# Capacity experts on one Trainium2 core: token blocks finished one at a time, the next block's inverse deviation ahead of each scatter

## The chip, the cores and the metric

The kernel runs on one core of one Trainium2 chip, in one launch. The metric is the device time of that core in microseconds (us): the median of three runs of the whole program.

## The reference

Four layers follow each other on 8 x 512 tokens of 128 features, each with a residual and a layer norm behind it: attention with relative positions, a feed-forward layer of eight experts of which each token uses two, attention with a Gaussian bias, and a feed-forward layer of eight experts with a capacity. Only the last is touched. Cut to what matters:

```python
def _layernorm(x, axis=-1, eps=1e-05):
    m = jnp.mean(x, axis=axis, keepdims=True)
    v = jnp.var(x, axis=axis, keepdims=True)
    return (x - m) / jnp.sqrt(v + eps)

def _L1_ffn_ref(inputs, gate_w, w1, w2):
    E, F, CAP = 8, 512, 160
    tokens = inputs.reshape(-1, D)
    probs = jax.nn.softmax(tokens @ gate_w, axis=-1)
    expert_idx = jnp.argmax(probs, axis=-1)
    mask1 = jax.nn.one_hot(expert_idx, E, dtype=tokens.dtype)
    pos = (jnp.cumsum(mask1, axis=0) - 1.0).astype(jnp.int32)
    sec_mask = mask1[:, :, None] * jax.nn.one_hot(pos, CAP, dtype=tokens.dtype)
    expert_input = jnp.einsum('tec,td->ecd', sec_mask, tokens)
    h = jax.nn.relu(jnp.einsum('ecd,edf->ecf', expert_input, w1))
    expert_output = jnp.einsum('ecf,efd->ecd', h, w2)
    return jnp.einsum('tec,ecd->td', probs[:, :, None] * sec_mask, expert_output)

x = _layernorm(x + _L1_ffn_ref(x, gate_w, w1, w2), axis=-1)
```

Each expert takes its first 160 tokens; a token beyond that gets nothing from the layer and only its norm is left to do.

## The kernel before

The program is a chain of phases: set-up, relative attention, the two-of-eight experts, Gaussian attention (which also routes the tokens) and, last, `moe_capacity_phase`, the one that is changed. All five engines meet at a barrier between phases.

Ahead of the last phase GpSimd scatters each token's row to its expert's slot in a DRAM tensor, `slot_rows`, 1280 rows for 8 experts of 160 slots. Tokens over capacity were written to the output earlier. The last phase reads these rows back as ten blocks of 128 slots (`xe`, four loads), and then each engine runs its own program, written out by hand, with semaphores between them:

- TensorE transposes the rows (`rows_t`), computes an expert's hidden layer (`hidden`) and its transposed output (`output_t`), and turns a block of 128 slots back to rows in `y_ps` once the experts that it spans are done (`turn_output`, two buffers). ScalarE copies and applies the ReLU in between.
- VectorE first works out the token that each slot belongs to (`tokens`). Then for each block c, `finish(c)` makes the residual sum `y` from `y_ps`, its `bn_stats` and its `bn_aggr` (mean and variance, `mv`).
- The layer norm goes back and forth between two engines. VectorE adds epsilon (`variance`, tile `var`, semaphore `var_ready`), GpSimd raises it to the power -1/2 (`inverse_deviation`, tile `rstd`, semaphore `rstd_ready`), VectorE subtracts the mean and multiplies (`normalise`, tile `res`, semaphore `out_ready`), and GpSimd scatters the 128 rows to their tokens in the output with one indirect DMA a block (`scatter`).

Before the change this goes by `PAIRS1`: four pairs of blocks (0 and 1, ... 6 and 7), then block 8 and block 9 singly. For a pair, VectorE finishes both blocks, adds epsilon to both at once and waits for GpSimd; GpSimd takes the power of both, waits for VectorE's two normalised blocks, and issues two scatters. Only for the last two (single) blocks do both powers stand ahead of both scatters:

```python
            for i in range(len(PAIRS1) - 2):
                inverse_deviation(i)
                scatter(i)
```

The wait in `scatter` is carried by a register move (MOVE in the trace, of GpSimd's sequencer) that stands ahead of each indirect DMA. The phase ends when all ten scatters have landed.

Of the kernel before, what the change touches and what calls it, by code (L numbers as in the profile page):

```python
# [17 lines left out]
ALU = mybir.AluOpType  # L18
# [6 lines left out]
NT = B * S  # L25
# [2129 lines left out]
def moe_capacity_phase(nc, out, m):  # L2155

    with ExitStack() as ctx:
# [4 lines left out]
        CH = SLOTS1 // P  # L2163
# [4 lines left out]
        y = sb("c_y", [P, CH, D], F32)  # L2168
        res = sb("c_res", [P, CH, D], F32)
        st = sb("c_st", [P, CH, 6], F32)  # L2170
        mv = sb("c_mv", [P, CH, 2], F32)
        var, rstd = (sb(n, [P, CH], F32) for n in ("c_var", "c_rstd"))
        empty, tok = (sb(n, [P, CH], F32) for n in ("c_empty", "c_tok"))
        to_token = sb("c_to_token", [P, CH], U32)
# [5 lines left out]
        xt_mm, bank_out, h_mm, relu_done, y_mm, y_out, steps_done, tokens_done, out_ready, out_rows = (sem(n) for n in (  # L2180
            "xt_mm", "bank_out", "h_mm", "relu_done", "y_mm", "y_out", "steps", "tokens_done", "out_ready", "out_rows"))
        var_ready, rstd_ready, yt_mm = sem("var_ready"), sem("rstd_ready"), sem("yt_mm")
# [5 lines left out]

        last_of = [(P * (c + 1) - 1) // CAP for c in range(CH)]
        TURNS = [[c for c in range(CH) if last_of[c] == e] for e in range(E1)]  # L2190
        PAIRS1 = [(0, 2), (2, 4), (4, 6), (6, 8), (8, 9), (9, CH)]
        yt_ps = [xt_ps[k][:, 0:CAP] for k in range(2)]

        @block.sync
        def _(sp):
            sp.wait_ge(r.scattered, 16 * NCH)
            rows = r.slot_rows.rearrange("(t p) d -> p t d", p=P)
            for q, (c0, c1) in enumerate(LOADS):
                sp.dma_start(xe[:, c0:c1, :], rows[:, c0:c1, :]).then_inc(xe_in[q], 16)
# [71 lines left out]
        @block.vector  # L2271
        def _(dve):
            steps = Steps(dve, steps_done)

            def tokens(q):

                t = slice(*LOADS[q])
                dve.wait_ge(xe_in[q], 32)
                steps.step(nc.vector.tensor_scalar(empty[:, t], xe[:, t, D + 1], 0.0, OUT_OF_RANGE, ALU.is_equal, ALU.mult))
                steps.step(nc.vector.scalar_tensor_tensor(tok[:, t], xe[:, t, D + 1], -1.0, empty[:, t], ALU.add, ALU.add))  # L2280
                nc.vector.tensor_copy(to_token[:, t], tok[:, t]).then_inc(tokens_done, 1)

            def finish(c):
                dve.wait_ge(y_mm, c + 1)  # L2284
                nc.vector.scalar_tensor_tensor(y[:, c, :], y_ps[c % 2][:, 0:D], xe[:, c, D:D + 1], xe[:, c, 0:D],  # L2285
                                               ALU.mult, ALU.add).then_inc(y_out, 1)
                dve.wait_ge(y_out, c + 1)
                steps.step(nc.vector.bn_stats(st[:, c, :], y[:, c, :]))  # L2288
                steps.step(nc.vector.bn_aggr(mv[:, c, :], st[:, c, :]))  # L2289

            def variance(i):
                two = slice(*PAIRS1[i])
                nc.vector.tensor_tensor(var[:, two], mv[:, two, 1], m.eps[:, 0:PAIRS1[i][1] - PAIRS1[i][0]], ALU.add).then_inc(var_ready, 1)  # L2293

            def normalise(i):
                dve.wait_ge(rstd_ready, i + 1)
                for c in range(*PAIRS1[i]):
                    last = nc.vector.tensor_scalar(res[:, c, :], y[:, c, :], mv[:, c, 0:1], rstd[:, c:c + 1],  # L2298
                                                   ALU.subtract, ALU.mult)
                last.then_inc(out_ready, 1)  # L2300

            for q in range(4):
                tokens(q)
            for i, blocks in enumerate(PAIRS1):
                for c in range(*blocks):
                    finish(c)
                variance(i)
                if i < len(PAIRS1) - 2:
                    normalise(i)
            for i in range(len(PAIRS1) - 2, len(PAIRS1)):  # L2310
                normalise(i)

        @block.gpsimd
        def _(pool):
            out_flat = out.rearrange("b s d -> (b s) d")

            def inverse_deviation(i):
                two = slice(*PAIRS1[i])
                pool.wait_ge(var_ready, i + 1)  # L2319
                nc.gpsimd.tensor_tensor(rstd[:, two], var[:, two], m.mhalf[:, 0:PAIRS1[i][1] - PAIRS1[i][0]], ALU.pow).then_inc(rstd_ready, 1)  # L2320

            def scatter(i):
                pool.wait_ge(out_ready, i + 1)
                for c in range(*PAIRS1[i]):
                    nc.gpsimd.indirect_dma_start(out=out_flat, out_offset=bass.IndirectOffsetOnAxis(ap=to_token[:, c:c + 1], axis=0),  # L2325
                                                 in_=res[:, c, :], in_offset=None, bounds_check=NT - 1,
                                                 oob_is_err=False).then_inc(out_rows, 16)

            pool.wait_ge(tokens_done, 4)
            for i in range(len(PAIRS1) - 2):  # L2330
                inverse_deviation(i)
                scatter(i)
            for i in range(len(PAIRS1) - 2, len(PAIRS1)):
                inverse_deviation(i)
            for i in range(len(PAIRS1) - 2, len(PAIRS1)):
                scatter(i)
            pool.wait_ge(out_rows, 16 * CH)

# [11 lines left out]
def build(nc, io, out):  # L2351
    ctx = ExitStack()
    with ctx:
# [50 lines left out]
        with ExitStack() as c1:  # L2404
            gauss_memory(nc, c1, m)
            moe_top2_phase(nc, io, m)
            routing_memory(nc, c1, m)
            gauss_attention_phase(nc, io, out, m)
            moe_capacity_phase(nc, out, m)
# [27 lines left out]
```

## Time and profile before

| | us |
|---|---|
| Median of three runs | 1573.88 (1572.33 to 1574.44) |
| The profiled execution's own time | 1571.84 |
| Its span, first to last instruction | 1570.0 |
| Its mean granted TensorE clock | 0.968 of full |
| GpSimd busy, of the span | 831.0 |
| VectorE busy, of the span | 1129.1 |

The span is what the profile's rows add up to. The profiled execution took 1.84 us more than its span, which lies outside what the rows show. The last phase is the stretch from 1529.7 us of the span to its end. Shares of busy time over the whole span say nothing of it: it is 2.6% of the span, and it comes after everything else.

### The profile page before, as it was taken

To read this page: it belongs to the slowest core of one execution; us is meant where nothing else is said; L and a number is where in the kernel's file an instruction comes from. 1 tells how busy PE (TensorE), PEld (TensorE's weight loads), DVE (VectorE), ACT (ScalarE), POOL (GpSimd) and SP (SyncE) were. 2 spreads that over 40 slices of the span, in tenths; PEclk is the share of its full clock that TensorE was granted. 3 is DMA by queue.
4 is the path that set the end of the run, shared out by engine and by line. 5 is a ranking of instruction groups with operands and counts; after the bars stand their busy time and mean duration, and the time that the engine had idled before them with its cause. 6 is when DMAs were issued, how large, how long until landed. Compare 5 with 4: busy or idle time off the path is not lost. (4 is left out here: it accounts for less than half of the span.)

```text
span 1570.0 us, 37779 instructions
## 1 busy us (share of the span) xinstructions
PE 1412.7 (90%) x12163; PEld 804.4 (51%) x12163; DVE 1129.1 (72%) x2584; ACT 990.6 (63%) x2128; POOL 831.0 (53%) x1009
## 2 busy tenths in 40 slices
PE   5999999999999999999978999888888888887835
PEld 3666666666666666666646776522332332332215
DVE  5657666675766667676587888888888888888833
ACT  2666665666666666666647888747677677675722
POOL 4676777677677767767765445621222231231633
PEclk8999999999999999999989999979999999999968
DMA  6100000000010001001000000131111111111201
GB/s 196 30 22 22 27 23 20 20 27 20 20 27 20 20 22 26 20 20 27 20 18 2 0 0 5 44 83 45 45 34 39 42 34 47 39 32 56 57 8 34
DMA packets 74396, 50.83 MB, mean 32 GB/s; under 512 B 31099, under 2 KB 63728, under 8 KB 74192
## 3 DMA queue, kind: packets, MB, share of 16 engines
q1 hardware_dynamic: 71232, 45.70, 10.7%
q10 hardware_dynamic: 1760, 3.02, 0.6%
q0 software_dynamic: 1344, 1.33, 0.3%
q8 instruction: 35, 0.57, 0.2%
q14 instruction: 25, 0.20, 0.1%
HBM read 38.18 MB, written 13.28 MB: 33 GB/s over the span
## 5 line engine op out<-in xcount | busy, mean ns | idle before, releaser
L620 ACT ACTIVATE prob<-score_ps,nmax 128x512 f32<-128x512 f32 (+3 forms) x512 | 266.8, 528 | 149.6 <-DVE nmax L692 149.6
L692 DVE TENSOR_REDUCE nmax<-score_ps 128x1 f32<-128x512 f32 (+3 forms) x512 | 225.2, 482 | 184.5 <-PE score_ps L498 179.5
L1988 DVE TENSOR_REDUCE a_nm<-a_s 128x1 f16<-128x512 f32 x512 | 323.9, 686 | 41.6 <-PE a_s L1824 38.8
L1946 ACT ACTIVATE a_pt<-a_st 128x1024 f32<-128x1024 f32 x256 | 261.7, 1024 | 123.2 <-PE a_st L1828 122.5
L1824 PE MATMUL a_s<-a_kop,a_qop 64*128 64x512 f16 x512 | 184.9, 402 | 61.0 <-DVE a_nm L1988 54.4
L510 PE MATMUL pt_ps<-ident,prob 128*128 128x128 f32 x1280 | 182.8, 273 | 2.6 <-ACT pt L629 1.4
L629 ACT ACTIVATE pt<-pt_ps 128x512 f32<-128x512 f32 (+1 forms) x192 | 102.9, 536 | 123.7 <-PE pt_ps L510 123.7
L1828 PE MATMUL a_st<-a_qop,a_kop 64*128 64x512 f16 x512 | 174.9, 394 | 0.0
L1860 PE MATMUL a_pv<-a_pt,a_vaug 128*32 128x256 f32 x2048 | 166.0, 396 | 7.6 <-ACT a_pvs L1951 5.7
L817 POOL TENSOR_SCALAR_AFFINE_SELECT k_h<-k 64x512 f16<-64x512 f32 x130 | 80.7, 621 | 171.6 <-ACT k L653 159.1
L510 PEld LDWEIGHTS pt_ps<-ident,prob 128*128 128x128 f32 x1280 | 145.7, 141 | 35.2 <-ACT pt L629 1.6
L820 POOL TENSOR_TENSOR q_l<-q,q_h 128x512 f16<-128x512 f32 x130 | 150.5, 1158 | 10.8
L820 POOL TENSOR_TENSOR k_l<-k,k_h 64x512 f16<-64x512 f32 x130 | 150.4, 1157 | 10.8
L495 PE MATMUL score_ps<-k_h,q_h 128*128 128x512 f16 (+3 forms) x512 | 153.8, 300 | 0.6 <-POOL q_l L820 0.6
L497 PE MATMUL score_ps<-k_h,q_l 128*128 128x512 f16 (+3 forms) x512 | 153.9, 301 | 0.0
L496 PE MATMUL score_ps<-k_l,q_h 128*128 128x512 f16 (+3 forms) x512 | 153.9, 301 | 0.0
L522 PE MATMUL pv_ps<-pt,v 128*64 128x512 f32 (+3 forms) x1024 | 151.9, 439 | 0.0
L707 DVE COPY pt<-pt_ps 128x512 f32<-128x512 f32 (+1 forms) x192 | 114.8, 598 | 49.6 <-PE pt_ps L510 47.2
L1824 PEld LDWEIGHTS a_s<-a_kop,a_qop 64*128 64x128 f16 x512 | 42.1, 94 | 183.3 <-DVE a_nm L1988 145.7
L1255 POOL TENSOR_TENSOR hid_l<-hid,hid_h 128x512 f16<-128x512 f32 x65 | 75.7, 1165 | 81.9 <-ACT hid_h L1157 81.8
L712 DVE SCALAR_TENSOR_TENSOR q<-proj_ps,q_bias,q_mult 128x512 f32<-128x512 f32 x130 | 97.3, 748 | 29.1 <-PE proj_ps L466 28.8
L498 PE MATMUL score_ps<-causal,ident_bf 128*128 128x128 bf16 x512 | 112.5, 220 | 0.0
(389 smaller groups left out, 3118.6 us busy)
## 6 DMA issues: line engine op xcount, KB each, us to landing
r_bc<-r_parts SPq DMA_DIRECT2D x128, 128.0 KB, 2.8
a_qop<-q_parts SPq DMA_DIRECT2D x64, 64.0 KB, 1.9
a_kop<-k_parts SPq DMA_DIRECT2D x64, 64.0 KB, 1.9
e_w<-in_L_ffn_w_dram SPq DMA_DIRECT2D x16, 256.0 KB, 3.1
x_tok<-in_L_attn_input_dram SPq DMA_DIRECT2D x4, 512.0 KB, 13.3
r_parts<-rsum SPq DMA_DIRECT2D x128, 2.0 KB, 2.1
q_parts<-a_q_h SPq DMA_DIRECT2D x16, 128.0 KB, 2.3
k_parts<-a_k_h SPq DMA_DIRECT2D x16, 128.0 KB, 2.3
```

The lines of the kernel that those rows point to most:

```text
L495: nc.tensor.matmul(o, q_h[h][:, qs], m.k_h[h][:, 0:w], start=True, stop=False)
L496: nc.tensor.matmul(o, q_h[h][:, qs], m.k_l[h][:, 0:w], start=False, stop=False)
L497: nc.tensor.matmul(o, q_l[h][:, qs], m.k_h[h][:, 0:w], start=False, stop=False)
L510: mm = nc.tensor.transpose(pt_ps[use % 2][:, col + (c - j) * P:col + (c - j + 1) * P], prob[h][:, P_OFF[c] + j * P:P_OFF[c] + (j + 1) * P] ...
L620: ins = nc.scalar.activation(prob[h][:, P_OFF[c]:P_OFF[c] + w], score_ps[u][:, col:col + w], ACT.Exp, bias=nmax[h][:, c:c + 1], accum_out= ...
L692: ins = nc.vector.tensor_reduce(nmax[h][:, c:c + 1], score_ps[u][:, col:col + P * (c + 1)], AX.X, ALU.max, negate=True)
L820: return nc.gpsimd.tensor_tensor(lo, src, hi, ALU.subtract)
L1824: nc.tensor.matmul(s_ps[j][:, :], qop[tile_rows[j], t, g, c * P:(c + 1) * P], kop[tile_rows[j], t, g, :], start=True, stop=True).then_inc( ...
L1828: return nc.tensor.matmul(st_ps[t][:, j, :], kop[tile_rows[j], t, g, kc * P:(kc + 1) * P], qop[tile_rows[j], t, g, :], start=True, stop=True)
L1860: mm = nc.tensor.matmul(pv_ps[32 * hh:32 * hh + 32, cols], vaug[:, kc, G * g + hh, :], pt[kc % 2][hh // 2][:, hh % 2, cols], start=(kc == ...
L1946: nc.scalar.activation(pt[kc % 2][r][:, :, :], st_ps[r][:, :, :], ACT.Exp, scale=1.0 / SC).then_inc(exp_done[r], 1)
L1988: nc.vector.tensor_reduce(nm[g % 2][:, c, hh:hh + 1], s_ps[j][:, :], AX.X, ALU.max, negate=True).then_inc(max_done[j], 1)
```

## The change

`PAIRS1` goes. VectorE adds epsilon in `finish(c)`, one block at a time, and normalises block c - 1 only after it has finished block c. GpSimd takes the power of block 0, and from then on the power of block c stands ahead of the scatter of block c - 1. Ten powers of one column take the place of four of two columns and two of one; ten additions of epsilon take the place of six. Scatters and normalisations remain ten each, and each scatter now has a wait of its own.

```diff
-        PAIRS1 = [(0, 2), (2, 4), (4, 6), (6, 8), (8, 9), (9, CH)]
...
                 steps.step(nc.vector.bn_aggr(mv[:, c, :], st[:, c, :]))
-
-            def variance(i):
-                two = slice(*PAIRS1[i])
-                nc.vector.tensor_tensor(var[:, two], mv[:, two, 1], m.eps[:, 0:PAIRS1[i][1] - PAIRS1[i][0]], ALU.add).then_inc(var_ready, 1)
-
-            def normalise(i):
-                dve.wait_ge(rstd_ready, i + 1)
-                for c in range(*PAIRS1[i]):
-                    last = nc.vector.tensor_scalar(res[:, c, :], y[:, c, :], mv[:, c, 0:1], rstd[:, c:c + 1],
-                                                   ALU.subtract, ALU.mult)
-                last.then_inc(out_ready, 1)
+                nc.vector.tensor_tensor(var[:, c:c + 1], mv[:, c, 1:2], m.eps[:, 0:1], ALU.add).then_inc(var_ready, 1)
+
+            def normalise(c):
+                dve.wait_ge(rstd_ready, c + 1)
+                nc.vector.tensor_scalar(res[:, c, :], y[:, c, :], mv[:, c, 0:1], rstd[:, c:c + 1],
+                                        ALU.subtract, ALU.mult).then_inc(out_ready, 1)
...
-            for i, blocks in enumerate(PAIRS1):
-                for c in range(*blocks):
-                    finish(c)
-                variance(i)
-                if i < len(PAIRS1) - 2:
-                    normalise(i)
-            for i in range(len(PAIRS1) - 2, len(PAIRS1)):
-                normalise(i)
+            finish(0)
+            for c in range(1, CH):
+                finish(c)
+                normalise(c - 1)
+            normalise(CH - 1)
...
             pool.wait_ge(tokens_done, 4)
-            for i in range(len(PAIRS1) - 2):
-                inverse_deviation(i)
-                scatter(i)
-            for i in range(len(PAIRS1) - 2, len(PAIRS1)):
-                inverse_deviation(i)
-            for i in range(len(PAIRS1) - 2, len(PAIRS1)):
-                scatter(i)
+            inverse_deviation(0)
+            for c in range(1, CH):
+                inverse_deviation(c)
+                scatter(c - 1)
+            scatter(CH - 1)
             pool.wait_ge(out_rows, 16 * CH)
```

On GpSimd, in the last phase of the kernel before, from the first power on (L2320 is the power, L2325 the scatter; 128x2 is a power of two columns; the list ends with the last scatter of the third pair):

```order
L2320 TENSOR_TENSOR c_rstd<-c_var,mhalf 128x2 [waits c_var_ready,c_tokens_done]
L2325 DMA out_dram<-c_res,c_to_token 4096x128 [waits c_out_ready]
L2325 DMA out_dram<-c_res,c_to_token 4096x128
L2320 TENSOR_TENSOR c_rstd<-c_var,mhalf 128x2 [waits c_var_ready]
L2325 DMA out_dram<-c_res,c_to_token 4096x128 [waits c_out_ready]
L2325 DMA out_dram<-c_res,c_to_token 4096x128
```

On GpSimd at the same place of the changed kernel (L2310 is the power, L2314 the scatter):

```order
L2310 TENSOR_TENSOR c_rstd<-c_var,mhalf 128x1 [waits c_var_ready,c_tokens_done]
L2310 TENSOR_TENSOR c_rstd<-c_var,mhalf 128x1 [waits c_var_ready]
L2314 DMA out_dram<-c_res,c_to_token 4096x128 [waits c_out_ready]
L2310 TENSOR_TENSOR c_rstd<-c_var,mhalf 128x1 [waits c_var_ready]
L2314 DMA out_dram<-c_res,c_to_token 4096x128 [waits c_out_ready]
L2310 TENSOR_TENSOR c_rstd<-c_var,mhalf 128x1 [waits c_var_ready]
L2314 DMA out_dram<-c_res,c_to_token 4096x128 [waits c_out_ready]
```

A scatter now waits for a block whose power stood one scatter further up, where before it waited for blocks whose power stood directly ahead of it; in return a power stands ahead of every scatter but the last.

On VectorE, in the kernel before, the second pair from its first residual sum to the next pair's (L2285 the residual sum, L2288 and L2289 the statistics, L2293 epsilon, L2298 the normalisation):

```order
L2285 SCALAR_TENSOR_TENSOR c_y<-c_y_ps,c_xe 128x128 [waits c_y_mm]
L2288 BN_STATS c_st<-c_y 128x6 [waits c_y_out]
L2289 BN_AGGR c_mv<-c_st 128x2 [waits c_steps]
L2285 SCALAR_TENSOR_TENSOR c_y<-c_y_ps,c_xe 128x128 [waits c_y_mm,c_steps]
L2288 BN_STATS c_st<-c_y 128x6 [waits c_y_out]
L2289 BN_AGGR c_mv<-c_st 128x2 [waits c_steps]
L2293 TENSOR_TENSOR c_var<-c_mv,ln_eps 128x2 [waits c_steps]
L2298 TENSOR_SCALAR c_res<-c_y,c_mv,c_rstd 128x128 [waits c_rstd_ready]
L2298 TENSOR_SCALAR c_res<-c_y,c_mv,c_rstd 128x128
L2285 SCALAR_TENSOR_TENSOR c_y<-c_y_ps,c_xe 128x128 [waits c_y_mm]
```

On VectorE in the changed kernel, blocks 2 and 3 at the same place (L2284 the residual sum, L2289 epsilon, L2293 the normalisation):

```order
L2284 SCALAR_TENSOR_TENSOR c_y<-c_y_ps,c_xe 128x128 [waits c_y_mm]
L2287 BN_STATS c_st<-c_y 128x6 [waits c_y_out]
L2288 BN_AGGR c_mv<-c_st 128x2 [waits c_steps]
L2289 TENSOR_TENSOR c_var<-c_mv,ln_eps 128x1 [waits c_steps]
L2293 TENSOR_SCALAR c_res<-c_y,c_mv,c_rstd 128x128 [waits c_rstd_ready]
L2284 SCALAR_TENSOR_TENSOR c_y<-c_y_ps,c_xe 128x128 [waits c_y_mm]
L2287 BN_STATS c_st<-c_y 128x6 [waits c_y_out]
L2288 BN_AGGR c_mv<-c_st 128x2 [waits c_steps]
L2289 TENSOR_TENSOR c_var<-c_mv,ln_eps 128x1 [waits c_steps]
L2293 TENSOR_SCALAR c_res<-c_y,c_mv,c_rstd 128x128 [waits c_rstd_ready]
```

The normalisation that follows a block's epsilon is now that of the block before it, so VectorE waits for a power that was asked for one block earlier.

## Rows read from the trace of the kernel before

**Rows 1.** Chain of waits that ended last, second pair: start us, us, what.

```profile
1549.88 0.76 POOL c_rstd L2320
1550.66 0.62 DVE c_res L2298 x2
...
1551.30 0.03 POOLq L2325
1551.33 0.51 issue
1551.84 0.03 POOLq L2325
1551.87 0.20 issue
1552.07 1.03 POOL out_dram L2325
...
1553.41 0.97 POOL out_dram L2325
...
1554.39 0.74 POOL c_rstd L2320
```

**Rows 2.** GpSimd's timeline, last phase: start us, us, what, idle before and releaser.

```profile
1545.34 0.72 POOL L2320 TENSOR_TENSOR c_rstd<-c_var,mhalf 128x2 f32<-128x2 f32 x1 [18.56 <-DVE c_var L2293]
...
1563.40 1.11 POOL L2320 TENSOR_TENSOR c_rstd<-c_var,mhalf 128x1 f32<-128x1 f32 x2
1565.18 1.03 POOL L2325 DMA_INDIRECT out_dram<-c_res,c_to_token  x1 [0.67 <-DVE c_res L2298]
1566.52 0.97 POOL L2325 DMA_INDIRECT out_dram<-c_res,c_to_token  x1 [0.30 <-issue]
```

**Rows 3.** Instructions of the scatter's line, L2325: time from issue to landing.

```profile
DMA to landing us min/median/max: 2.2/2.3/3.4
```

**Rows 4.** TensorE's timeline in the last phase: blocks turned back to rows.

```profile
1548.28 0.38 PE L2232 MATMUL c_y_ps<-ident,c_y_t 128*128 128x128 f32 x2
...
1556.54 0.80 PE L2232 MATMUL c_y_ps<-ident,c_y_t 128*128 128x128 f32 x2 [0.40 <-ACT c_y_t L2255]
```

**Rows 5.** VectorE's timeline in the last phase.

```profile
1545.02 0.16 DVE L2293 TENSOR_TENSOR c_var<-c_mv,ln_eps 128x2 f32<-128x2 f32 x1
...
1549.60 0.16 DVE L2293 TENSOR_TENSOR c_var<-c_mv,ln_eps 128x2 f32<-128x2 f32 x1
...
1560.18 0.35 DVE L2285 SCALAR_TENSOR_TENSOR c_y<-c_y_ps,c_xe 128x128 f32<-128x128 f32 x1
...
1561.11 0.16 DVE L2293 TENSOR_TENSOR c_var<-c_mv,ln_eps 128x1 f32<-128x1 f32 x1
1561.19 0.34 DVE L2285 SCALAR_TENSOR_TENSOR c_y<-c_y_ps,c_xe 128x128 f32<-128x128 f32 x1
...
1564.03 0.34 DVE L2298 TENSOR_SCALAR c_res<-c_y,c_mv,c_rstd 128x128 f32<-128x128 f32 x1 [1.75 <-POOL c_rstd L2320]
```

**Rows 6.** GpSimd's timeline in the phase before, where scatters follow arithmetic.

```profile
1470.85 1.01 POOL L2122 TENSOR_TENSOR a_scale<-a_scale,mhalf 128x4 f32<-128x4 f32 x1
1472.04 1.04 POOL L2144 DMA_INDIRECT slot_rows<-x_rows,r_to_slot  x1 [0.18 <-issue]
...
1476.29 1.04 POOL L2144 DMA_INDIRECT slot_rows<-x_rows,r_to_slot  x1 [0.17 <-issue]
```

**Rows 7.** Instructions of the routing scatter's line, L2144: durations ns, first and last start.

```profile
L2144 POOLq MOVE  x32: 29/29/41, 1444.7 to 1522.7; - x32
L2144 POOL DMA_INDIRECT slot_rows<-x_rows,r_to_slot x32: 966/971/1217, 1445.6 to 1525.8; - x32
```

**Rows 8.** Groups of the last phase by line and shape: busy us, mean ns.

```profile
L2320 POOL TENSOR_TENSOR c_rstd<-c_var,mhalf 128x2 f32<-128x2 f32 x4 | 2.9, 737 | 18.6 <-DVE c_var L2293 18.6
L2320 POOL TENSOR_TENSOR c_rstd<-c_var,mhalf 128x1 f32<-128x1 f32 x2 | 1.1, 572 | 0.0
```

**Rows 9.** VectorE's timeline beside the first scatter of rows 6.

```profile
1472.28 1.11 DVE L123 TENSOR_SCALAR a_xn<-a_y,a_mv,a_rstd 128x128 f32<-128x128 f32 x4
```

More of the change, by code:

```diff
@@ L2315, in _, with inverse_deviation, scatter @@
             out_flat = out.rearrange("b s d -> (b s) d")
[L2317 to L2327, printed above, removed]
-            pool.wait_ge(tokens_done, 4)
-            for i in range(len(PAIRS1) - 2):
-                inverse_deviation(i)
-                scatter(i)
-            for i in range(len(PAIRS1) - 2, len(PAIRS1)):
-                inverse_deviation(i)
-            for i in range(len(PAIRS1) - 2, len(PAIRS1)):
-                scatter(i)
+            def inverse_deviation(c):
+                pool.wait_ge(var_ready, c + 1)
+                nc.gpsimd.tensor_tensor(rstd[:, c:c + 1], var[:, c:c + 1], m.mhalf[:, 0:1], ALU.pow).then_inc(rstd_ready, 1)
+            def scatter(c):
+                pool.wait_ge(out_ready, c + 1)
+                nc.gpsimd.indirect_dma_start(out=out_flat, out_offset=bass.IndirectOffsetOnAxis(ap=to_token[:, c:c + 1], axis=0),
+                                             in_=res[:, c, :], in_offset=None, bounds_check=NT - 1,
+                                             oob_is_err=False).then_inc(out_rows, 16)
+            pool.wait_ge(tokens_done, 4)
+            inverse_deviation(0)
[3 more added lines that the diff above has]
+            scatter(CH - 1)
             pool.wait_ge(out_rows, 16 * CH)
```

## The prediction

> **What bounds the kernel now.** I read the chain of waits that ended last, then the timelines of GpSimd, TensorE and VectorE in the last phase. The last phase runs alone at the end of the program, so whatever the phase loses or gains is lost or gained by the program; no later work can take it back. In the chain one pair of blocks goes round a single loop between two engines [rows 1]: the power of two columns 0.76 us, two normalisations on VectorE 0.62, then 0.80 from the end of the second normalisation (1551.27) to the start of the first scatter (1552.07), then scatters of 1.03 and 0.97 with 0.30 between them. The next power starts at 1554.39, 4.51 after the last one. The 0.80 is not work of GpSimd's engine: it is the sequencer's MOVE, which carries the wait, 0.51 until the next MOVE, and 0.20 more. For 1.4 us of each 4.51 GpSimd's engine has nothing to do, and VectorE, with 0.62 of normalising and two blocks to finish, has less work than GpSimd.
>
> The last pair, whose powers stand ahead of both scatters, shows what remains: powers at 1563.40, scatters at 1565.18 and 1566.52, the last one ending at 1567.49 [rows 2]. It lands 2.2 to 2.3 us after its issue as a rule, 3.4 at most [rows 3], and the span closes at 1570.0. That tail of 2.5 us behind the last scatter is the same in both kernels.
>
> TensorE is not what GpSimd waits for once the phase is under way. Blocks 3 and 4 are turned back to rows by 1548.66, the last two by 1557.34 [rows 4], when the kernel before has started its fifth scatter. Ahead of that it is: block 1's variance is ready at 1545.18 and block 3's at 1549.76, and both follow TensorE's turns closely [rows 4, 5].
>
> **The change part by part.** *Work on VectorE.* A block costs, from the start of the residual sum to the end of epsilon, 1560.18 to 1561.27, 1.09 us; the next operation starts 0.08 before that end, and a normalisation is 0.34 [rows 5]. The four more epsilons (0.16 each, 0.6 us in all) are VectorE's own, and it is idle for more than that; hidden. In all a block is 1.09 + 0.34 - 0.08 = 1.35 of VectorE, against 1.8 of GpSimd below, so VectorE does not become the bound.
>
> *The start.* Until block 3 the changed kernel goes at TensorE's pace. Block 3's variance comes at 1549.76 as before, since VectorE waited for TensorE there. VectorE then normalises block 2 from 1549.68 to 1550.02 (its power was asked for one block earlier), and GpSimd's power of block 3 runs from about 1549.92 (a power started 0.16 after its variance in [rows 2, 5]) to 1550.52. The scatter of block 2 may start 0.80 after its normalisation, 1550.82, and ends at 1551.86 (two periods of 1.83, below, from the first power's 1545.34 in rows 2 are over by then, so the scatters of blocks 0 and 1 don't stand in the way). Before, that scatter started at 1552.07 and ended at 1553.10.
>
> *The steady part.* From there GpSimd's engine alternates: power of block c, scatter of block c - 1. Each period is
>
> - 0.01 from the end of a scatter to the next power, as in rows 1 (1553.41 + 0.97 to 1554.39);
> - 0.60 for a power of one column behind a scatter: started at 1563.40, and VectorE, which follows a power by 0.03, started at 1564.03 [rows 2, 5]. The mean of the two such powers is 0.57, of the two-column ones 0.74 [rows 8]; the bounds are 0.55 and 0.74;
> - the gap from power to scatter, of which see below: 0.18;
> - 1.04 for a scatter behind arithmetic (0.97 behind another scatter, the lower bound) [rows 1, 6].
>
> That makes 1.83 us a block. Powers 4 to 9 with scatters 3 to 8 are six periods, 10.98; scatter 9 follows scatter 8 without a power, 0.30 + 0.97. The last scatter ends at 1551.86 + 10.98 + 1.27 = 1564.11, against 1567.49: **3.4 us less**.
>
> *The gap is the term on which it rests.* The kernel before has no scatter of this phase whose wait was over long before its turn; rows 2 print 0.67 for the last pair, but there the first normalisation ended at 1564.37, and 1564.37 + 0.80 is 1565.17: the sequencer's path, not the power, set that start. In the changed kernel the normalised block is ready 0.37 after its own power (0.03 + 0.34); with the sequencer's 0.80 the scatter could go 1.17 after that power, while the engine is busy with the scatter before it and the next power until 0.18 + 1.04 + 0.01 + 0.60 = 1.83. So the 0.80 has 0.8 us of cover, if the sequencer prepares a scatter while the engine is still at work. The phase before shows that it does: the routing scatters' last MOVE stands at 1522.7, the last of these scatters starts at 1525.8, and all 32 have a MOVE each [rows 7]. There a scatter behind a power, with no wait left, starts 0.18 after it, and behind another operation 0.17 [rows 6]. I take 0.18. If the cover is gone, the gap is up to 0.80; the step between two scatters, 0.30, is the nearest row between.
>
> *Contention.* Normalisations now run beside scatters, which they did not before. The row that bears on it has four normalisations of the same shape, 1472.28 to 1473.39 [rows 9], beside a scatter that took 1.04 [rows 6], no more than the 1.03 of one with VectorE idle [rows 2]. I charge nothing. The Trainium skill, page "SBUF — State Buffer", section "SBUF: two separate sides", states the opposite case: while VectorE runs an operation that takes both read ports, GpSimd cannot write the descriptors of its DMAs. By that rule a scatter would be held up for the length of a normalisation, and the trace does not agree here, by the two rows just named; rival 2 is what it would cost.
>
> *Supply and the other queues.* Block 4's variance is ready at about 1551.1 (1550.02 + 1.09), 0.8 before its power can start at 1551.87. For block 9 VectorE has to normalise block 7 first (power from 1557.36 to 1557.96, so 1558.3), and finishes block 9 by 1559.4; its power's turn is at 1561.0. SP, ScalarE and TensorE get nothing new. Behind GpSimd's waits stand only its own powers and scatters. More scatters are in flight at a time (one in 1.83 us against a landing of 2.3), but routing scatters follow each other by 1.3 us already (0.97 + 0.30).
>
> **The sum.** The profiled execution goes from 1571.84 to about 1568.4. It lies 2.0 below the median of the runs shown, 1573.88; from that median the same 3.4 gives 1570.5, which I predict. With the better bounds (power 0.55, scatter 0.97, gap 0.17) a period is 1.70 and the gain 4.2; with a gap of 0.30 it is 1.95 and the gain 2.7. So the likeliest case reaches from 1569.7 to 1571.2.
>
> **Rivals.**
>
> 1. *The sequencer does not prepare a scatter behind a power that has not run.* Then every scatter pays the 0.80 after the power, 2.45 a period. With a gap g the last scatter ends at 1562.73 + 7g (power 3 ends at 1550.52; a gap and 1.04 for scatter 2, six periods of 1.65 + g, and 1.27), so 0.80 gives 1568.3, **0.8 us slower** than before, 1574.7; it turns from gain to loss at a gap of 0.68. Rows 7 speak against it, but none of those scatters had a wait of its own between powers. 6%.
> 2. *Normalisations hold up scatters after all*: 0.34 on each of seven scatters is 2.4, gain 1.0, 1572.9. Rows 6 and 9 speak against it. 5%.
> 3. *The last landing gets longer* as scatters come closer: 3.4 instead of 2.3 [rows 3] on the last one costs 1.1, gain 2.3, 1571.6. One of ten scatters did it, in the middle. 6%.
> 4. *A loss outside the phase*, by another placing of the program's instructions: nothing in the profile speaks for it; 3.2 us or more would be needed to be seen as slower. 3%.
>
> My forecast has the remaining 80%.
>
> **How the numbers follow.** About 0.2%, 3.15 us here, is what a measurement of this kernel can tell from no change, and 3.4 is 0.22%: the mechanism can be right and the verdict still fall on either side. Of the 80%, with a gain of 2.7 to 4.2 and medians that vary by some tenths of a us, I give 52 to faster and 28 to within 0.2%. Rivals 1 to 3 are within 0.2% (17), rival 4 slower (3). The range takes in rivals 2 and 3 above, and below the gain of 4.2 with the spread of the runs before (their lowest is 1.55 under their median): 1568.4 to 1573.6.
>
> **What the profile after would show.** Right: in GpSimd's timeline ten powers of 0.55 to 0.60, each but the first followed by one scatter after 0.17 to 0.18, scatters 1.83 apart from block 2 on, the last one ending 3.4 earlier counted from the end of the loads, and no wait of GpSimd for a normalisation from block 3 on. Wrong: gaps near 0.67 or 0.80 (rival 1), scatters of 1.3 or more (rival 2), or GpSimd waiting for variances behind block 4, which would mean that supply and not GpSimd sets the pace. The forecast falls with the gap, above all.

## Result and profile after

The changed kernel takes 1568.88 us, the median of 18 runs (1567.06 to 1571.02), against 1572.26 (18 runs, 1569.85 to 1574.44) for the kernel before: a ratio of 0.9979, 95% interval 0.9973 to 0.9986. That is 0.21% or 3.4 us faster: the interval excludes no change, and the size is just over the 0.2% that the prediction took as the least that can be told. The forecast gain was 3.4 us; its absolute time, 1570.5, was 1.6 too high because it started from a median of three runs, 1573.88, that lies 1.6 above that of the longer series. The profiled executions go from 1571.84 to 1568.38 us, 3.46 less.

GpSimd's timeline of the last phase, changed kernel (columns as in [rows 2]; L2310 is the power, L2314 the scatter):

```profile
1546.18 1.04 POOL L2314 DMA_INDIRECT out_dram<-c_res,c_to_token  x1 [0.44 <-issue]
1547.44 0.59 POOL L2310 TENSOR_TENSOR c_rstd<-c_var,mhalf 128x1 f32<-128x1 f32 x1 [0.23 <-DVE c_var L2289]
...
1549.73 0.59 POOL L2310 TENSOR_TENSOR c_rstd<-c_var,mhalf 128x1 f32<-128x1 f32 x1 [0.27 <-DVE c_var L2289]
1550.70 1.03 POOL L2314 DMA_INDIRECT out_dram<-c_res,c_to_token  x1 [0.38 <-issue]
1551.77 0.58 POOL L2310 TENSOR_TENSOR c_rstd<-c_var,mhalf 128x1 f32<-128x1 f32 x1
1552.53 1.03 POOL L2314 DMA_INDIRECT out_dram<-c_res,c_to_token  x1 [0.18 <-issue]
1553.60 0.58 POOL L2310 TENSOR_TENSOR c_rstd<-c_var,mhalf 128x1 f32<-128x1 f32 x1
1554.36 1.03 POOL L2314 DMA_INDIRECT out_dram<-c_res,c_to_token  x1 [0.18 <-issue]
...
1561.70 1.03 POOL L2314 DMA_INDIRECT out_dram<-c_res,c_to_token  x1 [0.18 <-issue]
1563.04 0.97 POOL L2314 DMA_INDIRECT out_dram<-c_res,c_to_token  x1 [0.30 <-issue]
```

Up to the power at 1549.73 GpSimd waits for variances, as TensorE delivers the blocks. From the power at 1551.77 on a power stands behind each scatter and a scatter 0.18 behind each power, and scatters start 1.83 apart (one 1.86): 1552.53, 1554.36, ... 1561.70. The last one ends at 1564.01, against 1567.49 before [rows 2]; the forecast was 1564.11. Before, a pair went round in 4.51 [rows 1], 2.25 a block.

The chain of waits that ended last, same kernel, one period and the next power (columns as in [rows 1]):

```profile
1551.77 0.58 POOL c_rstd L2310
1552.35 0.18 issue
1552.53 0.32 POOL out_dram L2314
1552.85 0.74 issue
1553.60 0.58 POOL c_rstd L2310
```

VectorE is no longer in it. The normalisations (0.62) and the sequencer's 0.80 that [rows 1] had in every pair are gone; the 0.74 is no idle time of the engine, since the scatter's 1.03 runs on under it in the timeline.

VectorE's timeline, same kernel, the normalisations of blocks 3, 4 and 5 and what stands between them:

```profile
1550.81 0.34 DVE L2293 TENSOR_SCALAR c_res<-c_y,c_mv,c_rstd 128x128 f32<-128x128 f32 x1
...
1552.38 0.41 DVE L2293 TENSOR_SCALAR c_res<-c_y,c_mv,c_rstd 128x128 f32<-128x128 f32 x1 [0.23 <-POOL c_rstd L2310]
1553.23 0.35 DVE L2284 SCALAR_TENSOR_TENSOR c_y<-c_y_ps,c_xe 128x128 f32<-128x128 f32 x1 [0.44 <-PE c_y_ps L2231]
...
1554.23 0.38 DVE L2293 TENSOR_SCALAR c_res<-c_y,c_mv,c_rstd 128x128 f32<-128x128 f32 x1
```

The surprise stands here. A normalisation that starts 0.12 to 0.15 ahead of a scatter takes 0.38 to 0.41 instead of 0.34 [rows 5]; one that does not, like that at 1550.81, keeps 0.34.

The groups of the last phase by line and shape in the kernel after (columns as in [rows 8]), first the normalisations, then the powers:

```profile
L2293 DVE TENSOR_SCALAR c_res<-c_y,c_mv,c_rstd 128x128 f32<-128x128 f32 x10 | 3.8, 377 | 2.1 <-POOL c_rstd L2310 2.1
...
L2310 POOL TENSOR_TENSOR c_rstd<-c_var,mhalf 128x1 f32<-128x1 f32 x10 | 5.9, 586 | 17.9 <-DVE c_var L2289 17.7
```

The instructions of the scatter's line in the same kernel land as they did [rows 3], and none takes the 3.4 that one took before:

```profile
DMA to landing us min/median/max: 2.2/2.3/2.8
```

### The profile page after: what moved, and what is told of

It reads as the page before. It is cut to its first block and busy times, and to the rows that moved or that the text cites. A ratio compares the mean times of both kernels' runs of the same rounds, so it can differ in the third digit from the quotient of the medians.

```text
span 1566.6 us, 37783 instructions
## 1 busy us (share of the span) xinstructions
PE 1413.7 (90%) x12163; PEld 804.9 (51%) x12163; DVE 1129.5 (72%) x2588; ACT 990.2 (63%) x2128; POOL 833.1 (53%) x1013
```

## Experiments

Two kinds of comparison are used. Timed runs have a ratio and an interval. Where a run has one time only, the measure is the stretch from the start of TensorE's first `c_y_ps` to the end of the last scatter, which leaves out whatever differs ahead of it: **26.05 us before (1541.43 to 1567.48; the rounded figures of [rows 2] add up to 1567.49), 22.63 after (1541.38 to 1564.01)**, 3.42 less. All edits are to the changed kernel. The ratios below are not plain quotients of medians; those (before: 1571.87, 20 runs) are 1.0036, 0.9994 and 0.9964 for the three timed versions, in the order in which they come, each inside its interval. TensorE's timeline where the stretch starts, before and after:

```profile
1541.43 0.27 PE L2232 MATMUL c_y_ps<-ident,c_y_t 128*128 128x128 f32 x1
```

```profile
1541.38 0.27 PE L2231 MATMUL c_y_ps<-ident,c_y_t 128*128 128x128 f32 x1
```

**Theory.** The gain is the sequencer's 0.80 and the wait for VectorE, taken off the path because a power and a scatter of other blocks cover them. Rivals: smaller steps alone (single blocks) bring it; or the cover is not there or is thin; or a normalisation beside a scatter holds it up.

### Single blocks without the power ahead

```diff
             for c in range(1, CH):
-                inverse_deviation(c)
                 scatter(c - 1)
+                inverse_deviation(c)
```

> The changed kernel with two lines of GpSimd swapped: scatter c - 1 stands ahead of the power of block c, so blocks are single but no power stands ahead of a scatter that it does not belong to. My theory (the look-ahead makes the gain, because it covers the sequencer's 0.80 us and the normalisation): from block 1 on a period is power 0.58 + 0.03 + normalisation 0.4 + 0.80 + scatter 1.03 + 0.03 = 2.9 us instead of 1.83, the last scatter ends about 9 us later than in the changed kernel, so some 5.7 us slower than the kernel before (0.36%). Rival (the gain comes from finishing blocks singly, which lets the first scatter start early): within 1 us of the changed kernel, faster than before.

Measured: 1577.45 us (9 runs), ratio to the kernel before 1.0030 (1.0021 to 1.0040), slower; the stretch takes 31.34, 5.29 more than before. GpSimd's timeline of this kernel:

```profile
1553.00 1.03 POOL L2314 DMA_INDIRECT out_dram<-c_res,c_to_token  x1 [1.19 <-DVE c_res L2293]
1554.07 0.58 POOL L2310 TENSOR_TENSOR c_rstd<-c_var,mhalf 128x1 f32<-128x1 f32 x1
1555.83 1.03 POOL L2314 DMA_INDIRECT out_dram<-c_res,c_to_token  x1 [1.19 <-DVE c_res L2293]
```

A period is 2.83: power 0.58, 1.19 of idle time (the normalisation and the sequencer's path), scatter 1.03, 0.03. Finishing blocks singly is a loss by itself, since each block pays what a pair paid once. The order on GpSimd is what brings the gain.

### Pairs with the power ahead

VectorE adds epsilon for a pair and normalises one pair behind; on GpSimd:

```diff
-            for c in range(1, CH):
+            for c in range(2, CH, 2):
                 inverse_deviation(c)
+                scatter(c - 2)
                 scatter(c - 1)
+            scatter(CH - 2)
             scatter(CH - 1)
```

> Pairs of blocks as before, but the power of the next pair stands ahead of the two scatters of a pair, and VectorE normalises one pair behind. My theory (look-ahead is what counts): the period per pair is 0.74 + 0.18 + 1.03 + 0.30 + 0.97 + 0.03 = 3.25, cheaper than two of 1.83, but the first scatter has to wait for the second pair's variance (block 3, about 1549.7) and starts some 4.5 us later than in the changed kernel; the last scatter ends about 1.3 us later than in the changed kernel and 2.2 earlier than before: 1.9986 of before at most, that is 0.14% faster. Rival (single blocks make the gain): no faster than before, or slower by the late start of 3 us.

(The "1.9986 of before" in it is a slip for 0.9986.) Measured: 1570.97 us (11 runs), ratio 0.9993 (0.9984 to 1.0002), not told from no change; the stretch takes 24.12, 1.93 less than before. GpSimd's timeline:

```profile
1551.12 1.04 POOL L2318 DMA_INDIRECT out_dram<-c_res,c_to_token  x1 [0.30 <-issue]
...
1553.45 0.75 POOL L2314 TENSOR_TENSOR c_rstd<-c_var,mhalf 128x2 f32<-128x2 f32 x1
1554.38 1.04 POOL L2318 DMA_INDIRECT out_dram<-c_res,c_to_token  x1 [0.19 <-issue]
...
1556.71 0.73 POOL L2314 TENSOR_TENSOR c_rstd<-c_var,mhalf 128x2 f32<-128x2 f32 x1
```

A pair takes 3.26, 1.63 a block, less than the 1.83 of single blocks. But the first scatter starts 9.44 after the first `c_y_ps` (1541.68 in this trace) instead of 4.80 (1546.18 in the changed kernel), since two pairs have to be there first. So each half does its own work: the power ahead takes out the waits, single blocks let the row of scatters begin earlier. Together they give 3.42, the power ahead alone 1.93, single blocks alone a loss of 5.29. The timed ratio is smaller than the trace's 1.93, which is 0.12%, but its interval holds that.

### Copies on VectorE beside scatters

Three copies of no use, behind the normalisations of blocks 4, 6 and 8:

```diff
+            def beside():
+                nc.vector.tensor_copy(spare[:, :], xe_t[:, 0:8 * P])
...
                 normalise(c - 1)
+                if c in (5, 7, 9):
+                    beside()
```

> The changed kernel with a copy of 128 x 1024 fp32 values, from SBUF to SBUF and of no use, on VectorE behind the normalisations of blocks 4, 6 and 8, so that it runs beside the scatters of blocks 3, 5 and 7. My theory (VectorE does not hold up a scatter's descriptors): these three scatters take 1.03 to 1.05 as the others, and the last scatter ends within 0.3 us of the changed kernel's. Rival (rule of the Trainium skill, page SBUF - State Buffer, that an operation of VectorE that takes both read ports locks GpSimd out): these three scatters are longer by about the time that the copy still has to run, 0.5 to 1 us each, and the last one ends 1.5 to 3 us later.

Measured: 1566.76 us (one run); the stretch takes 22.60, as in the changed kernel. VectorE's timeline, then GpSimd's:

```profile
1550.88 0.41 DVE L2297 TENSOR_SCALAR c_res<-c_y,c_mv,c_rstd 128x128 f32<-128x128 f32 x1 [0.23 <-POOL c_rstd L2316]
1551.21 0.68 DVE L2293 COPY c_spare<-c_xe_t 128x1024 f32<-128x1024 f32 x1
```

```profile
1551.03 1.03 POOL L2320 DMA_INDIRECT out_dram<-c_res,c_to_token  x1 [0.18 <-issue]
```

A copy that starts 0.18 behind the start of a scatter and runs beside it for 0.68 costs the scatter nothing. By this run alone contention would seem settled; the next one shows that it isn't.

### The normalisation made late

One copy (0.70 us) between the wait for the power and the normalisation of blocks 4, 6 and 8:

```diff
                 dve.wait_ge(rstd_ready, c + 1)
+                if c in (4, 6, 8):
+                    for k in range(1):
+                        steps.step(nc.vector.tensor_copy(spare[:, :], xe_t[:, 0:8 * P]))
```

> The changed kernel with one copy of 128x1024 fp32 (of no use, 0.68 us and a 0.04 gap each) on VectorE between the wait for a block's power and its normalisation, in the last phase's blocks 4, 6 and 8. The normalisations of these three blocks end 0.72 us later than in the changed kernel. Theory (the 0.8 us between a block's normalisation and its scatter lies beside GpSimd's scatter of the block before and its power of the next, with some 0.76 us to spare): from the power's end GpSimd's own row needs 0.18 + 1.03 + 0.03 + 0.58 + 0.18 = 2.01 to the block's scatter, the normalisation ends 0.44 after the power and the path behind it takes 0.80, so 0.76 is to spare and 0.72 fits: the scatters of blocks 4, 6 and 8 stay where they were to 0.1 us, and from the first c_y_ps to the last scatter's end it takes 22.6 to 22.8 us (22.63 in the changed kernel). Rival (the scatter follows its normalisation with little cover, since the sequencer takes the addresses only once the power before it is done): each delay is paid nearly whole, 0.6 to 0.7 at three scatters, 24.5 to 24.8 us in all.

Measured: 1569.93 us (one run); the stretch takes 23.88, 1.25 more than the changed kernel's and between what both sides expected. GpSimd's timeline, and the copy and normalisation of block 4 in VectorE's:

```profile
1552.16 0.58 POOL L2314 TENSOR_TENSOR c_rstd<-c_var,mhalf 128x1 f32<-128x1 f32 x1
1552.93 1.45 POOL L2318 DMA_INDIRECT out_dram<-c_res,c_to_token  x1 [0.18 <-issue]
...
1555.17 1.03 POOL L2318 DMA_INDIRECT out_dram<-c_res,c_to_token  x1 [0.18 <-issue]
```

```profile
1552.78 0.70 DVE L2296 COPY c_spare<-c_xe_t 128x1024 f32<-128x1024 f32 x1 [0.22 <-POOL c_rstd L2314]
1553.51 0.35 DVE L2297 TENSOR_SCALAR c_res<-c_y,c_mv,c_rstd 128x128 f32<-128x128 f32 x1
```

On the cover the theory holds: block 4's scatter, at 1555.17, still stands 0.18 behind the power ahead of it, that of block 5, though its own normalisation ended 0.67 later. The loss is elsewhere, and neither side had it: block 3's scatter, which the copy overlaps by a start 0.15 ahead of it, takes 1.45 instead of 1.03. Three of these are 1.25, the whole loss. Since the longer scatter adds 0.42 of cover, this run alone shows only that 0.25 or more is there; the next ones measure it.

With two copies (`range(2)`), the delay is 1.43:

> As the run with one copy, with two copies in a row (0.68 us and a 0.04 gap each): the normalisations of blocks 4, 6 and 8 end 1.43 us later than in the changed kernel. Theory (0.76 us to spare): 0.67 stays uncovered at each of three scatters, 2.0 us in all, and from the first c_y_ps to the last scatter's end it takes 24.3 to 24.8 us; the idle time ahead of the three scatters is 0.18 + 0.67 = 0.85 us. Rival (little cover): 1.3 to 1.4 at three scatters, 26.5 to 26.9 us, and 1.5 us of idle time ahead of each.

Measured: 1572.92 us (one run); the stretch takes 24.49, within what the theory expected, but for a reason that was partly another. GpSimd's timeline, and the copies and normalisation of block 4 in VectorE's:

```profile
1555.31 1.45 POOL L2318 DMA_INDIRECT out_dram<-c_res,c_to_token  x1 [0.18 <-issue]
1556.79 0.60 POOL L2314 TENSOR_TENSOR c_rstd<-c_var,mhalf 128x1 f32<-128x1 f32 x1
1557.77 1.03 POOL L2318 DMA_INDIRECT out_dram<-c_res,c_to_token  x1 [0.38 <-issue]
```

```profile
1555.16 1.42 DVE L2296 COPY c_spare<-c_xe_t 128x1024 f32<-128x1024 f32 x2 [0.23 <-POOL c_rstd L2314]
1556.62 0.34 DVE L2297 TENSOR_SCALAR c_res<-c_y,c_mv,c_rstd 128x128 f32<-128x128 f32 x1
```

Now the gap ahead of block 4's scatter is 0.38, 0.20 more than 0.18. The normalisation ended at 1556.96, and the scatter starts 0.81 behind it: the path of 0.80 of [rows 1], laid open again. The exposed part is not the expected 0.67 but 0.20, since the longer scatter gave 0.42 more of cover, and the normalisation, which no longer stands beside a scatter's start, took 0.06 less (0.67 - 0.42 - 0.06 = 0.19). Three times 0.42 + 0.20 is 1.86, and 22.63 + 1.86 is 24.49. So some 0.76 is to spare behind the normalisation, where the prediction had 0.8, and beyond that each tenth is paid. The scatter takes 1.45, as beside one copy: it waits for the first copy only, and the second runs beside it and ends 0.18 ahead of its end (1556.58 against 1556.76).

### What holds up a scatter

What kind of operation on VectorE lengthens a scatter if it is under way 0.15 ahead of the scatter's start? Three runs put another operation in place of the late copy: a normalisation eight times as long, an addition of two arrays, and a copy half as long.

```diff
+                if c in (4, 6, 8):
+                    steps.step(nc.vector.tensor_scalar(spare[:, :], xe_t[:, 0:8 * P], mv[:, c, 0:1], rstd[:, c:c + 1], ALU.subtract, ALU.mult))
```

> The changed kernel with one operation of no use on VectorE right behind the wait for the power of blocks 4, 6 and 8, in the place where the run with one late copy has a 128x1024 copy: here a normalisation of 128x1024 (the same operation as the kernel's own, subtract and multiply by two columns, eight times as long, some 0.7 us). It starts 0.15 ahead of GpSimd's scatter of the block before. In the run with one late copy that scatter took 1.45 instead of 1.03, ending 0.91 after the copy did. 
Measured: 1569.87 us (one run), stretch 22.86. The scatter beside the long normalisation takes 1.04, the long normalisation 0.87 (how long it takes alone was not measured):

```profile
1553.89 1.04 POOL L2317 DMA_INDIRECT out_dram<-c_res,c_to_token  x1 [0.18 <-issue]
...
1555.80 1.03 POOL L2317 DMA_INDIRECT out_dram<-c_res,c_to_token  x1 [0.27 <-issue]
```

```profile
1553.74 0.87 DVE L2295 TENSOR_SCALAR c_spare<-c_xe_t,c_mv,c_rstd 128x1024 f32<-128x1024 f32 x1 [0.23 <-POOL c_rstd L2313]
1554.65 0.34 DVE L2296 TENSOR_SCALAR c_res<-c_y,c_mv,c_rstd 128x128 f32<-128x128 f32 x1
```

Here the normalisation behind it ends 0.85 later than in the changed kernel, past the cover, and the next gap is 0.27. It ended at 1555.00, 0.81 ahead of its scatter, the same path again.

```diff
+                    steps.step(nc.vector.tensor_tensor(spare[:, 0:5 * P], xe_t[:, 0:5 * P], xe_t[:, 2 * P:7 * P], ALU.add))
```

> As the run with a long normalisation, with an addition of two 128x640 fp32 arrays in its place (some 0.7 us, two inputs from SBUF, one output). The Trainium skill, page 'SBUF — State Buffer', section 'SBUF: two separate sides', has an operation of two SBUF inputs hold the pair of ports shared with GpSimd only against an operation of GpSimd that reads SBUF. Apart from the page: if two inputs make VectorE take the same path as the copy, the scatters beside it take 1.03 plus what is left of the addition behind 0.13 of the scatter, 1.4 to 1.5; if only copies and normalisations of one fp32 input do so, they stay at 1.03 to 1.04.

Measured: 1570.02 us (one run), stretch 24.31. The scatter takes 1.58, more than the 1.4 to 1.5 expected, since the addition took 0.83 and not 0.7:

```profile
1552.58 1.58 POOL L2317 DMA_INDIRECT out_dram<-c_res,c_to_token  x1 [0.18 <-issue]
```

```profile
1552.43 0.83 DVE L2295 TENSOR_TENSOR c_spare<-c_xe_t 128x640 f32<-128x640 f32 x1 [0.23 <-POOL c_rstd L2313]
```

```diff
+                    steps.step(nc.vector.tensor_copy(spare[:, 0:4 * P], xe_t[:, 0:4 * P]))
```

> As the run with one late copy, with a copy of 128x512, half as long (0.35 to 0.41 us, ending 0.20 to 0.27 after the scatter's start, as the kernel's normalisations do). Theory A (the kind decides): the scatter still waits for the copy's end and needs 0.91 from there, 1.10 to 1.18 us. Theory B (the length decides): the scatter takes 1.03 to 1.04 and the copy 0.06 more than alone, as a normalisation of that length does.

Measured: 1567.89 us (one run), stretch 23.08. The scatter takes 1.19:

```profile
1551.57 1.19 POOL L2317 DMA_INDIRECT out_dram<-c_res,c_to_token  x1 [0.18 <-issue]
```

```profile
1551.42 0.43 DVE L2295 COPY c_spare<-c_xe_t 128x512 f32<-128x512 f32 x1 [0.23 <-POOL c_rstd L2313]
```

The length does not decide. A short copy that ends 0.28 after the scatter's start (1551.42 + 0.43 - 1551.57), 0.02 later than the kernel's own normalisations do, lengthens it; a normalisation that ends 0.72 after it does not. Beside copies and the addition a scatter ends 0.91 behind the end of VectorE's operation, whatever its length: 1551.57 + 1.19 - 1551.85, 1552.93 + 1.45 - 1553.48, 1552.58 + 1.58 - 1553.26 (0.90 to 0.91). A scatter of 1.03 thus has a point 0.13 behind its start at which it has to wait for them. A copy that starts at 0.18, as in the run with copies beside scatters, is past that point and costs nothing.

The kind does not decide alone either. In the run of pairs one normalisation starts 0.16 ahead of a scatter (0.155 in the trace's ns; those of the changed kernel start 0.149 ahead at most). It keeps its 0.35, and the scatter takes 1.10 and ends 0.91 behind it, as behind a copy. VectorE's timeline of that run (the first normalisation of the last pair), then GpSimd's:

```profile
1560.73 0.35 DVE L2294 TENSOR_SCALAR c_res<-c_y,c_mv,c_rstd 128x128 f32<-128x128 f32 x1 [1.04 <-POOL c_rstd L2314]
```

```profile
1560.89 1.10 POOL L2318 DMA_INDIRECT out_dram<-c_res,c_to_token  x1 [0.19 <-issue]
```

### A version that takes the power off GpSimd

ScalarE takes one over the root of variance plus epsilon, VectorE normalises a block right behind its statistics, and GpSimd only scatters:

```diff
+            def deviation(c):
+                act.wait_ge(var_ready, c + 1)
+                nc.scalar.activation(rstd[:, c:c + 1], mv[:, c, 1:2], ACT.Abs_reciprocal_sqrt, bias=m.eps[:, 0:1]).then_inc(rstd_ready, 1)
...
-            inverse_deviation(0)
-            for c in range(1, CH):
-                inverse_deviation(c)
-                scatter(c - 1)
-            scatter(CH - 1)
+            for c in range(CH):
+                scatter(c)
```

> The inverse deviation moves from GpSimd to ScalarE (reciprocal square root of the variance, epsilon as its bias, its table loaded at the phase's start), VectorE normalises each block right behind its statistics, and GpSimd does nothing but scatter. My theory (GpSimd's period sets the changed kernel's end from block 3 on): without powers scatters can follow each other by 1.27 us, so TensorE's and VectorE's pace takes over; block 9 is normalised about 1560, the last scatter ends about 1561.7, 2.3 us earlier than in the changed kernel and some 5.6 earlier than before (0.36%). Rival (scatters, as 1.83 apart in the changed kernel, are held by the DMAs themselves or by TensorE's supply): no more than 0.5 us from the changed kernel.

Measured: 1566.17 us (5 runs, 1564.47 to 1568.59), ratio to the kernel before 0.9957 (0.9943 to 0.9971), faster than the kernel before, and its interval lies below that of the changed kernel (0.9973 to 0.9986); the stretch takes 20.44, 5.61 less than before. GpSimd's timeline, then VectorE's:

```profile
1555.41 0.97 POOL L2317 DMA_INDIRECT out_dram<-c_res,c_to_token  x1 [0.54 <-issue]
1556.93 0.97 POOL L2317 DMA_INDIRECT out_dram<-c_res,c_to_token  x1 [0.54 <-issue]
1558.74 0.97 POOL L2317 DMA_INDIRECT out_dram<-c_res,c_to_token  x1 [0.84 <-DVE c_res L2302]
```

```profile
1555.79 0.35 DVE L2302 TENSOR_SCALAR c_res<-c_y,c_mv,c_rstd 128x128 f32<-128x128 f32 x1 [0.36 <-ACT c_rstd L2258]
1557.33 0.62 DVE L2302 TENSOR_SCALAR c_res<-c_y,c_mv,c_rstd 128x128 f32<-128x128 f32 x1 [0.39 <-ACT c_rstd L2258]
```

GpSimd now waits for VectorE again (0.54, 0.84), and from the fourth scatter on they start 1.28 to 1.81 apart, still less than 1.83: 2.19 less than the changed kernel over the stretch (22.63 against 20.44). The normalisation at 1557.33, 0.40 into a scatter (1556.93), takes 0.62 and ends 0.05 behind it, and one other at 0.41 does the same; the one at 1555.79, 0.37 into its scatter, takes 0.35. So VectorE can be held up too. It is not so for every late start: in the run with the long normalisation, the one that starts 0.76 into a scatter (1554.65 against 1553.89) takes 0.34.

## Why the prediction came out as it did

- **The bound** (a loop of two engines, with the sequencer's path on it) is shown: the run that puts the power back behind the scatter has the 1.19 in every block and is slower than before, 1.0030.
- **The start.** Forecast: block 2's scatter runs from 1550.82 to 1551.86. It ran from 1550.70 to 1551.73, with the path of 0.80 behind its normalisation open, as forecast. That is 0.12 early, and all of the 0.10 by which the end is early comes from here.
- **The period**, 1.83, came out to the hundredth (one of six is 1.86, behind a power of 0.61), but two of its terms missed in opposite directions: from scatter to power 0.03 instead of 0.01, and the power 0.58 instead of 0.60, so the exactness is in part luck. The gap of 0.18, the term on which it rested, and the scatter, 1.03 for 1.04, are as taken.
- **The cover** is shown by the late normalisations: 0.67 later costs no gap, and 1.40 (beside a scatter longer by 0.42) and 0.85 later lay the path of 0.81 open, with gaps 0.20 and 0.09 longer. It measures 0.76. The prediction's 0.8 holds only with the gap counted in: its 1.83 less 1.17 is 0.66, and 0.84 with the gap of 0.18. Rival 1 falls with this: the sequencer does prepare a scatter while the power ahead of it has not run.
- **Supply.** Block 9's variance was done by 1559.27 (forecast 1559.4), its power ran at 1560.94. VectorE waits for TensorE and GpSimd (0.44 and 0.23 in its rows of the changed kernel), and GpSimd does not wait for a variance behind block 3.
- **Contention was misread.** "I charge nothing" holds for the scatters of this kernel, which stay at 1.03, but the ground given does not. In [rows 6, 9] VectorE's operations start 0.24 behind the scatter's start (1472.28 against 1472.04), in the changed kernel 0.12 to 0.15 ahead of it, and that difference is what matters. The row was of the right shape at the wrong moment. Nor did the row contradict the rule of the Trainium skill that it set aside (page "SBUF — State Buffer", section "SBUF: two separate sides"), which favours whoever starts first: there the scatter did. The rule does act here, on copies, on the addition and on the one normalisation 0.16 ahead. The normalisations of this kernel start a hundredth of a us or so too late for that, and pay 0.04 to 0.07 themselves; that was in no term, and the slack hides it. That no scatter paid is luck, of a small size: had a normalisation of 0.34 acted as a copy does, its scatter would have ended 0.91 behind it, at 0.19 + 0.91 = 1.10 instead of 1.03, as the one in the run of pairs did: for the six that one stands beside 0.4 of the 3.4 us, less than the 2.4 of rival 2.
- **Landing and tail.** The longest landing is 2.8, and from the last scatter's end to the end of the span it is 2.56, as before the change (2.55), against 2.5. Rival 3 did not happen, and nothing showed of rival 4.

## What to carry to other kernels

An indirect DMA whose wait ends late costs its sequencer path, here 0.80, each time. Queue it behind arithmetic of the next block, and the path lies under that work, as long as its data are ready by that margin. Compare what a smaller step costs by itself: single blocks without the reordering were slower than pairs. And when a row is to show that two engines don't disturb each other, look not only at shapes but at which one starts first, and by how much.

## What the hardware showed unexpectedly

- A copy or a two-input addition of VectorE that starts 0.15 ahead of a scatter of GpSimd, and still runs 0.13 behind its start, holds it up: the scatter ends 0.91 behind that operation, after 1.19, 1.45 and 1.58 instead of 1.03. A copy that starts 0.18 into a scatter costs it nothing.
- A normalisation (subtract and multiply by two columns) that starts 0.12 to 0.15 ahead holds up nothing, at 0.41 or at 0.87 us; the short one takes 0.38 to 0.41 itself instead of 0.34. One that started 0.16 ahead took 0.35, and its scatter 1.10; two that started 0.05 ahead (in the run with copies beside scatters) took 0.34, and their scatters 1.03.
- Two normalisations started 0.40 and 0.41 into a scatter of 0.97 took 0.62 and 0.61 and ended 0.05 behind it; those started 0.37 into one took 0.35, and one started 0.76 into a scatter of 1.04 took 0.34.
- Left alone, a scatter takes 1.03 to 1.04 where GpSimd did arithmetic before it, also with 1.19 of idle time between (block by block with the power behind), and 0.97 behind another scatter.
